# Surplus chunks of a sparse aggregation in buffers of their own, and one tile load placed earlier in a queue

## The chip, the cores and the metric

One core of a Trainium2 chip runs the whole program. The time is device time in microseconds (us) of one launch, the median of several; lower is better. The engines are PE (TensorE), DVE (VectorE), ACT (ScalarE), POOL (GpSimd) and SP (the queue that issues plain transfers). TensorE has two clock levels, 1.2 and 2.4 GHz; the profile gives the granted level as a share of the higher one.

## What is computed

One layer of a graph network over 6250 nodes with 512 features and 106250 edges that are sorted by target node. Per node it adds a global attention over all nodes, a sum over the node's edges, and a value projection, and normalises the result:

```python
Q = relu(x @ Wq + bq);  V = x @ Wv + bv
Q = relu(layer_norm(Q)); H = (row sum of Q)**2 scaled to angles
former = (cosQ @ (cosQ.T @ V) + sinQ @ (sinQ.T @ V)) / norm      # cosQ = Q*cos(H), sinQ = Q*sin(H)
gcn    = segment_sum((x @ Wg)[src] * dinv[src] * dinv[dst], dst) + bg
out    = relu(layer_norm(former + gcn + V) * gamma + beta)
result = layer_norm(x + out)
```

The change concerns the `segment_sum`, and a load of V in the part `cosQ.T @ V`, `sinQ.T @ V`.

## The kernel before

Nodes are cut into 49 tiles of 128 (the last has 106). The table `scaled_g` (x @ Wg times dinv) is written to memory first, up to about 330 us. After that the **edge sum of one tile is one round**, and each of the 49 rounds is interleaved, by code that is written out chunk by chunk, with a share of the dense work:

- rounds 0 to 16: the products with Wq and Wv (`qv_round`, three node tiles a round);
- rounds 17 to 28: the sweep `cosQ.T @ V` (`m_rounds`, four node tiles a round, `span` 4);
- rounds 29 to 36: the sweep `sinQ.T @ V` (six node tiles a round, `span` 3);
- rounds 37 to 48: the output (`out_round`, four node tiles a round).

A **chunk** is 128 edges. Their source rows (128 x 512 floats, 256 KB) are gathered from the table by an indirect transfer that POOL issues (line 430); ACT rounds them to a high part (`hi_ring`, line 498); DVE builds the 128 x 128 one-hot matrix of the targets (line 791) and subtracts the high part in place (line 795); PE adds two products to the tile's bank (lines 1140 and 1142). The rows lie in a ring of 9 buffers (`row_ring`), the high parts and one-hots in rings of 3. POOL may therefore run up to 9 chunks ahead of PE: before it gathers into a slot it waits until the chunk that used the slot was summed (`chunk_summed`).

Each tile gets 18 chunks. **Where a tile's edges touch a nineteenth, the surplus chunk is handled behind the 18** by a loop that each engine runs under `If(surplus > 0)`, with the chunk's bounds read from `schedule` into registers (lines 219 and 220). The number of surplus chunks comes from the graph. All engines use slot 0 of the same rings for it, so all four wait until chunk 17 of the tile is summed: POOL before it copies the index and gathers (lines 436 to 442), ACT before it rounds (503 to 507), DVE before it builds the one-hot (809 to 815). Each of the three then also waits for `extra_summed`, the end of the surplus chunk's products (1151 and 1153), before it goes on; for POOL that is ahead of the first gather of the next tile. PE closes the tile with a small product (line 1157), and its end is used below as the end of a round.

In the two sweeps SP loads tiles of V into two slots of `stage` (`v_load`, line 338; a slot is free when `m_split` of the tile two before is done). ACT scales such a tile at line 571 and DVE takes its low part at line 924. At the start of a round SP first issues `own_load` (line 305), the tile's own rows of the table, which waits until DVE used the last ones (`add_own`, line 802, behind chunk 16 of the round before); the round's loads of V stand behind it in the queue. Its first V tile is used behind chunk 2 (first sweep) or chunk 1 (second), the own rows behind chunk 16.

Of the kernel before, what the change touches and what calls it, by code (L numbers as in the profile page):

```python
# [10 lines left out]
U32 = mybir.dt.uint32  # L11
# [24 lines left out]
def build_layer(nc, x, src, dst, Wq, bq, Wv, bv, Wg, bg, gamma, beta, out):  # L36
# [33 lines left out]
    with ctx:  # L70
# [20 lines left out]
        bias = sb("bias", [P, 2, D], F32)  # L91
        src_cols = sb("src_cols", [P, COLS], U16)
# [151 lines left out]
        def _(sp):  # L244
# [95 lines left out]
            def v_loads(sweep, loops, steps, seq0):  # L340

                for i in range(0, loops):
                    own_load(i + seq0)
                    for j in range(steps):
                        if j == steps - 1:
                            combine_load(i + seq0)
                        v_load(i * steps + (1 + j + sweep * TILES), (1 + j + sweep) % 2, i * steps + (1 + j))
# [40 lines left out]
        def _(pool):  # L388
# [24 lines left out]
            def gather_tile(seq):  # L413
# [20 lines left out]
                with pool.If(surplus > 0):  # L434
                    first, end = surplus_range(pool, seq)
                    wait_apart(pool, s["chunk_summed"], done(chunk_number(seq, PER_TILE - 1)))
                    with pool.Fori(first + PER_TILE, end) as c:
                        had = pool.snap(extras_done)
                        pool.tensor_copy(index_slots[:, 0:1], column(src_cols, c))\
                            .then_inc(s["extra_indexed"], 1)  # L440
                        wait_apart(pool, s["extra_indexed"], had + (1 + LEAD))
                        pool.indirect_dma_start(
                            out=plain(row_ring[0]), out_offset=None, in_=table,
                            in_offset=bass.IndirectOffsetOnAxis(ap=index_slots[:, 0:1], axis=0)
                        ).then_inc(s["extra_landed"], 16)
                        pool.wait_ge(s["extra_summed"], had + 1)
                        pool.reg_add(extras_done, extras_done, 1)
# [6 lines left out]
        def _(act):  # L454
# [45 lines left out]
            def extra_chunks(seq, surplus):  # L500
                with act.If(surplus > 0):
                    first, end = surplus_range(act, seq)
                    wait_apart(act, s["chunk_summed"], done(chunk_number(seq, PER_TILE - 1)))
                    with act.Fori(first + PER_TILE, end):
                        had = act.snap(extras_done)
                        act.wait_ge(s["extra_landed"], had * 16 + 16)
                        act.copy(hi_ring[0], plain(row_ring[0])).then_inc(s["extra_rounded"], 1)
                        act.wait_ge(s["extra_summed"], had + 1)
                        act.reg_add(extras_done, extras_done, 1)
# [138 lines left out]
        def _(dve):  # L648
# [156 lines left out]
            def extra_chunks(seq, surplus):  # L805

                with dve.If(surplus > 0):
                    first, end = surplus_range(dve, seq)
                    wait_apart(dve, s["chunk_summed"], done(chunk_number(seq, PER_TILE - 1)))
                    with dve.Fori(first + PER_TILE, end) as c:  # L810
                        had = dve.snap(extras_done)
                        dve.tensor_scalar(one_hot[:, 0, :], node_id[:, :], float(seq * P), column(dst_cols, c),
                                          ALU.add, ALU.is_equal)
                        dve.wait_ge(s["extra_rounded"], had + 1)
                        dve.tensor_tensor(row_ring[0], plain(row_ring[0]), plain(hi_ring[0]), ALU.subtract)\
                            .then_inc(s["extra_split"], 1)
                        dve.wait_ge(s["extra_summed"], had + 1)
# [233 lines left out]
        def _(pe):  # L1051
            for name in ("g_x_turned", "g_summed", "bins_used", "chunk_summed", "gcn_summed", 
                         "v_summed", "q_summed", "m_summed", "o_turned", "o_normed", "o_products"):
                pe.sem_inc(s[name], LEAD)
            extras_done = pe.alloc_register("pe_extras")
# [89 lines left out]
            def end_tile(seq, surplus):  # L1145
                with pe.If(surplus > 0):
                    first, end = surplus_range(pe, seq)
                    with pe.Fori(first + PER_TILE, end):
                        had = pe.snap(extras_done)
                        pe.wait_ge(s["extra_split"], had + 1)  # L1150
                        pe.matmul(gcn_banks[seq % 2][:, :], one_hot[:, 0, :], hi_ring[0], start=False, stop=False,
                                  skip_group_check=True)
                        pe.matmul(gcn_banks[seq % 2][:, :], one_hot[:, 0, :], row_ring[0], start=False, stop=False,
# [169 lines left out]
```

## Time and profile before

| | us |
|---|---|
| median of 3 timed runs (2085.64 to 2096.47) | 2087.8 |
| the profiled execution | 2103.92 |
| its span, first to last instruction | 2102.1 |
| PE busy | 1761.2 (84%) |
| DVE busy | 1647.3 (78%) |
| POOL busy | 1025.1 (49%) |
| ACT busy | 878.0 (42%) |
| granted clock, mean share | 0.903 |

The busy shares are means over stages that differ. A round's own time is read from the ends of the closing products of two tiles, and the time lost in one from the engine's idle time in the timeline. In the rows below, an entry in square brackets is the idle time of the engine just before the instruction and what ended it.

### The profile page before, as it was taken

The page shows a single profiled execution, that of the slowest core. Times are in us where ns is not written, and L with a number is a line of the kernel's source. Part 1 is how long each engine was busy: PE and PEld are TensorE (multiplying, and loading weights), DVE is VectorE, ACT ScalarE, POOL GpSimd, SP SyncE. Part 2 cuts the span into 40 slices and gives each one's busy share as a digit, 9 for nine tenths or more (in the row PEclk, how much of TensorE's full clock was granted, in tenths as well). Part 3 has the DMA queues.
Part 4 walks back from the last instruction along what each step waited for, and adds up shares of the span by engine and source line. Part 5 has one row for each costly group of instructions (what it writes and reads, how often), then busy time and mean ns, then how long its engine had stood idle before and what let it go on. Part 6 is the DMA issues. An engine that isn't in the chain of part 4 may idle for free.

```text
span 2102.1 us, 28091 instructions
## 1 busy us (share of the span) xinstructions
PE 1761.2 (84%) x8385; PEld 1399.6 (67%) x8385; DVE 1647.3 (78%) x3589; ACT 878.0 (42%) x1593; POOL 1025.1 (49%) x1105
## 2 busy tenths in 40 slices
PE   3888837999979996979998889979898897997896
PEld 2666625777757774858776767757676776776775
DVE  6888865888858887857785678868798897997997
ACT  1222213555535555535553456645332332442432
POOL 0000006776647776666774758768342542542540
PEclk9999967999989998989998899989888888898998
DMA  3544477888858887666775768867564663763662
GB/s 131 166 165 160 167 292 229 268 281 289 285 171 286 278 277 221 195 185 216 231 233 163 211 188 251 265 190 246 162 197 124 205 185 117 215 191 114 208 199 84
DMA packets 179600, 433.20 MB, mean 206 GB/s; under 512 B 24558, under 2 KB 26218, under 8 KB 179432
## 3 DMA queue, kind: packets, MB, share of 16 engines
q0 software_dynamic: 71120, 233.10, 37.4%
q1 hardware_dynamic: 87180, 159.65, 22.3%
q10 hardware_dynamic: 21132, 38.50, 4.9%
q8 instruction: 70, 1.15, 0.2%
q14 instruction: 98, 0.80, 0.1%
HBM read 354.13 MB, written 77.03 MB: 205 GB/s over the span
## 4 chain that ended last, share of the span: by engine, by line
PE 45%; DVE 34%; issue 7%; DMA 5%; ACT 4%; POOL 2%; SPq 1%; POOLq 1%; DVEq 0%; ACTq 0%; another core or an unknown queue 0%
PE bank L1062 9%; PE bank L1063 9%; PE bank L1061 9%; PE bank L1140 8%; PE bank L1142 7%; DVE stage L748 5%; DVE split L795 4%; DMA split<-scaled_g,index_slots 3%; DVE bn_parts L984 3%; DVE stage L745 2%; ACT split L498 2%; DVE rows L795 2%; DVE one_hot L791 2%; DVE stage L1005 2%; DVE operands L758 1%
## 5 line engine op out<-in xcount | busy, mean ns | idle before, releaser
L430 POOL DMA_INDIRECT split<-scaled_g,index_slots x490 | 524.8, 1071 | 340.3 <-PE bank L1142 201.7
L1140 PE MATMUL bank<-split,one_hot 128*128 128x512 f32 x882 | 395.0, 448 | 168.2 <-DVE split L795 94.2
L430 POOL DMA_INDIRECT rows<-scaled_g,index_slots x392 | 420.5, 1073 | 224.5 <-PE bank L1142 116.8
L498 ACT CAST split<-split 128x512 fp32r<-128x512 f32 x490 | 299.0, 617 | 442.2 <-PE bank L1142 246.2
L795 DVE TENSOR_TENSOR split<-split 128x512 fp32r<-128x512 f32 x490 | 337.7, 689 | 89.8 <-ACT split L498 73.9
L498 ACT CAST split<-rows 128x512 fp32r<-128x512 f32 x392 | 240.5, 617 | 334.3 <-PE bank L1142 249.3
L791 DVE TENSOR_SCALAR one_hot<-node_id,dst_slots 128x128 fp32r<-128x128 f32 x882 | 251.8, 285 | 133.3 <-PE bank L1142 74.8
L1140 PEld LDWEIGHTS bank<-split,one_hot 128*128 128x128 f32 x882 | 174.9, 198 | 255.0 <-issue 105.5
L1061 PE MATMUL bank<-weights,operands 128*128 128x512 f32 x784 | 336.0, 429 | 3.6 <-issue 3.6
L1062 PE MATMUL bank<-weights,operands 128*128 128x512 f32 x784 | 327.7, 418 | 0.0
L1063 PE MATMUL bank<-weights,operands 128*128 128x512 f32 x784 | 324.5, 414 | 0.0
L795 DVE TENSOR_TENSOR rows<-rows,split 128x512 fp32r<-128x512 f32 x392 | 270.6, 690 | 43.1 <-ACT split L498 33.8
L1142 PE MATMUL bank<-split,one_hot 128*128 128x512 f32 x490 | 204.4, 417 | 0.0
L419 POOL COPY dst_slots<-dst_cols 128x18 f32 x49 | 14.6, 297 | 369.0 <-issue 368.2
L1061 PEld LDWEIGHTS bank<-weights,operands 128*128 128x128 f32 x784 | 160.8, 205 | 39.6 <-issue 3.6
L1063 PEld LDWEIGHTS bank<-weights,operands 128*128 128x128 f32 x784 | 159.3, 203 | 38.7
L1062 PEld LDWEIGHTS bank<-weights,operands 128*128 128x128 f32 x784 | 160.2, 204 | 33.8
L1061 PE MATMUL bank<-operands 128*128 128x512 f32 x392 | 163.2, 416 | 0.0
L1062 PE MATMUL bank<-operands 128*128 128x512 f32 x392 | 159.5, 407 | 0.0
L1063 PE MATMUL bank<-operands 128*128 128x512 f32 x392 | 159.1, 406 | 0.0
L1142 PE MATMUL bank<-rows,one_hot 128*128 128x512 f32 x392 | 158.4, 404 | 0.0
L748 DVE TENSOR_TENSOR stage<-iota_bf,combine 128x1152 bf16<-128x1152 bf16 x98 | 125.9, 1284 | 0.0
(195 smaller groups left out, 2858.6 us busy)
## 6 DMA issues: line engine op xcount, KB each, us to landing
turned_x<-operands SPq DMA_DIRECT2D x49, 512.0 KB, 3.3
operands<-turned_x SPq DMA_DIRECT2D x49, 512.0 KB
stage<-values SPq DMA_DIRECT2D x98, 256.0 KB
stage<-in_x SPq DMA_DIRECT2D x96, 256.0 KB, 3.6
scaled_g<-nodes SPq DMA_DIRECT2D x49, 256.0 KB, 3.5
own_rows<-scaled_g SPq DMA_DIRECT2D x49, 256.0 KB
values<-stage ACTq DMA_DIRECT2D x49, 256.0 KB
combine<-values SPq DMA_DIRECT2D x49, 256.0 KB
```

The lines of the kernel that those rows point to most:

```text
L430: pool.indirect_dma_start(out=plain(row_ring[k % RING]), out_offset=None, in_=table, in_offset=bass.IndirectOffsetOnAxis(ap=index_slots[:, ...
L498: act.copy(hi_ring[k % SPLIT], plain(row_ring[k % RING])).then_inc(s["chunk_rounded"], 1)
L745: dve.tensor_tensor(div_hot[half][:, 0:count, 0:TILES], iota_bf[:, 0:TILES].unsqueeze(1).to_broadcast([P, count, TILES]), cols(dst_div).un ...
L748: dve.tensor_tensor(mod_hot[half][:, 0:count, :], iota_bf[:, :].unsqueeze(1).to_broadcast([P, count, P]), cols(dst_mod).unsqueeze(2).to_br ...
L791: dve.tensor_scalar(one_hot[:, k % SPLIT, :], node_id[:, :], float(seq * P), column(dst_slots, seq % 2 * PER_TILE + k), ALU.add, ALU.is_eq ...
L795: dve.tensor_tensor(row_ring[k % RING], plain(row_ring[k % RING]), plain(hi_ring[k % SPLIT]), ALU.subtract)\
L984: link(dve.bn_stats(bn_parts[:, 0, :], data))
L1061: pe.matmul(out_ap, a_hi, b_hi, start=start and n == 0, stop=False, skip_group_check=True)
L1062: pe.matmul(out_ap, a_hi, b_lo, start=False, stop=False, skip_group_check=True)
L1063: last = pe.matmul(out_ap, a_lo, b_hi, start=False, stop=stop and n == len(pairs) - 1, skip_group_check=True)
L1140: pe.matmul(gcn_banks[seq % 2][:, :], one_hot[:, slot, :], hi_ring[slot], start=k == 0, stop=False, skip_group_check=True)
L1142: pe.matmul(gcn_banks[seq % 2][:, :], one_hot[:, slot, :], row_ring[k % RING], start=False, stop=False, skip_group_check=True).then_inc(s[ ...
```

## The change

The surplus chunk gets four buffers of its own: `extra_row` for the gathered rows, `extra_hi` for the high part, `extra_hot` for the one-hot and `extra_index` for the index. The wait for chunk 17 goes on POOL, ACT and DVE; instead each waits, before it writes such a buffer, until the surplus chunk before was summed (`extra_summed`, which starts at `LEAD` = 18 counts). The wait for the surplus chunk's own products at the end of the loop goes on all three. PE's two products read the new buffers. Second, in both sweeps `own_load` moves behind the round's first `v_load`.

```diff
             def v_loads(sweep, loops, steps, seq0):
                 for i in range(0, loops):
-                    own_load(i + seq0)
                     for j in range(steps):
+                        if j == 1:
+                            own_load(i + seq0)
                         if j == steps - 1:
                             combine_load(i + seq0)
...
                 with pool.If(surplus > 0):
                     first, end = surplus_range(pool, seq)
-                    wait_apart(pool, s["chunk_summed"], done(chunk_number(seq, PER_TILE - 1)))
                     with pool.Fori(first + PER_TILE, end) as c:
                         had = pool.snap(extras_done)
-                        pool.tensor_copy(index_slots[:, 0:1], column(src_cols, c))\
+                        wait_apart(pool, s["extra_summed"], had + LEAD)
+                        pool.tensor_copy(extra_index[:, :], column(src_cols, c))\
                             .then_inc(s["extra_indexed"], 1)
                         wait_apart(pool, s["extra_indexed"], had + (1 + LEAD))
                         pool.indirect_dma_start(
-                            out=plain(row_ring[0]), out_offset=None, in_=table,
-                            in_offset=bass.IndirectOffsetOnAxis(ap=index_slots[:, 0:1], axis=0)
+                            out=plain(extra_row[:, :]), out_offset=None, in_=table,
+                            in_offset=bass.IndirectOffsetOnAxis(ap=extra_index[:, :], axis=0)
                         ).then_inc(s["extra_landed"], 16)
-                        pool.wait_ge(s["extra_summed"], had + 1)
...
-                    wait_apart(act, s["chunk_summed"], done(chunk_number(seq, PER_TILE - 1)))
                     with act.Fori(first + PER_TILE, end):
                         had = act.snap(extras_done)
                         act.wait_ge(s["extra_landed"], had * 16 + 16)
-                        act.copy(hi_ring[0], plain(row_ring[0])).then_inc(s["extra_rounded"], 1)
-                        act.wait_ge(s["extra_summed"], had + 1)
+                        act.wait_ge(s["extra_summed"], had + LEAD)
+                        act.copy(extra_hi[:, :], plain(extra_row[:, :])).then_inc(s["extra_rounded"], 1)
...
-                    wait_apart(dve, s["chunk_summed"], done(chunk_number(seq, PER_TILE - 1)))
                     with dve.Fori(first + PER_TILE, end) as c:
                         had = dve.snap(extras_done)
-                        dve.tensor_scalar(one_hot[:, 0, :], node_id[:, :], float(seq * P), column(dst_cols, c),
+                        dve.wait_ge(s["extra_summed"], had + LEAD)
+                        dve.tensor_scalar(extra_hot[:, :], node_id[:, :], float(seq * P), column(dst_cols, c),
                                           ALU.add, ALU.is_equal)
                         dve.wait_ge(s["extra_rounded"], had + 1)
-                        dve.tensor_tensor(row_ring[0], plain(row_ring[0]), plain(hi_ring[0]), ALU.subtract)\
+                        dve.tensor_tensor(extra_row[:, :], plain(extra_row[:, :]), plain(extra_hi[:, :]), ALU.subtract)\
                             .then_inc(s["extra_split"], 1)
-                        dve.wait_ge(s["extra_summed"], had + 1)
```

On POOL, behind the 18 gathers of the first tile, the program before reads as follows (`L442` is the surplus gather, `L447` the wait behind it; the next tile's gathers follow):

```order
L437 ISA [waits chunk_summed,setup_done]
L437 UNCONDITIONAL_BRANCH
L437 ISA
L439 COPY index_slots<-src_cols 128x1
L209 REGISTER_ALU
L442 DMA split<-scaled_g,index_slots 128x512 [waits extra_indexed,setup_done]
L446 REGISTER_ALU
L447 ISA [waits extra_summed]
```

and in the changed program (four to five lines further down in the file):

```order
L441 ISA
L441 UNCONDITIONAL_BRANCH
L441 ISA
L444 ISA [waits extra_summed,setup_done]
L444 COPY extra_index<-src_cols 128x1
L213 REGISTER_ALU
L447 DMA extra_row<-scaled_g,extra_index 128x512 [waits extra_indexed,setup_done]
L451 ISA
```

The wait for `chunk_summed` ahead of the copy and the wait for `extra_summed` behind the gather are gone; one for `extra_summed` of the surplus chunk before stands ahead of the copy.

On SP, at the start of the first sweep, the program before has (`stage<-values` is a load of V, `own_rows` the own rows, `combine` a third load that stays where it is):

```order
L338 DMA stage<-values 128x512
L305 DMA own_rows<-scaled_g 128x512
L338 DMA stage<-values 128x512 x3
L310 DMA combine<-values 128x512
L338 DMA stage<-values 128x512
L305 DMA own_rows<-scaled_g 128x512
```

and the changed one:

```order
L342 DMA stage<-values 128x512 x2
L309 DMA own_rows<-scaled_g 128x512
L342 DMA stage<-values 128x512 x2
L314 DMA combine<-values 128x512
L342 DMA stage<-values 128x512 x2
L309 DMA own_rows<-scaled_g 128x512
```

The own rows changed places with the first of the round's loads of V; nothing else moved.

## Rows read from the trace of the kernel before

**Rows 1.** Timeline of PE, end of round 8 and start of round 9.
```profile
594.39 0.79 PE L1151 MATMUL bank<-split,one_hot 128*128 128x512 f32 x1 [5.99 <-DVE split L815]
...
602.95 0.77 PE L1140 MATMUL bank<-split,one_hot 128*128 128x512 f32 x1 [4.57 <-DVE split L795]
```

**Rows 2.** Chain that ended last, same stretch: start us, us, what.
```profile
589.70 3.27 DMA split<-scaled_g,index_slots
...
598.00 3.44 DMA split<-scaled_g,index_slots
```

**Rows 3.** Timeline of POOL, same stretch: the copy of the surplus chunk's index.
```profile
588.76 0.19 POOL L439 CAST index_slots<-src_cols 128x1 uint32 x1 [14.00 <-PE bank L1142]
```

**Rows 4.** Instructions of line 442: durations ns min/median/max, first and last start.
```profile
L442 POOL DMA_INDIRECT split<-scaled_g,index_slots x7: 956/956/958, 589.7 to 1928.1; - x7
...
DMA to landing us min/median/max: 3.3/3.4/4.0
```

**Rows 5.** Stretches: length, busy PE, PEld, DVE, ACT, POOL, clock, DMA; surplus round pairs.
```profile
556.28:632.46 76.18, 58.66 (x222) 44.72 (x222) 48.29 (x116) 31.27 (x61) 40.31 (x47) 0.87 0.66 211
...
sum 154.58, PE 120.21 PEld 99.30 DVE 92.38 ACT 61.90 POOL 85.92; mean PE 60.10 PEld 49.65 DVE 46.19 ACT 30.95 POOL 42.96
...
1343.94:1414.40 70.46, 56.24 (x222) 43.10 (x222) 49.67 (x104) 37.17 (x63) 44.65 (x48) 0.90 0.68 209
...
sum 322.81, PE 271.39 PEld 218.39 DVE 263.08 ACT 110.10 POOL 126.17; mean PE 90.46 PEld 72.80 DVE 87.69 ACT 36.70 POOL 42.06
```

**Rows 6.** Stretches of rounds without a surplus chunk.
```profile
sum 370.35, PE 344.49 PEld 270.53 DVE 304.43 ACT 199.64 POOL 264.74; mean PE 172.25 PEld 135.26 DVE 152.22 ACT 99.82 POOL 132.37
...
941.12:1112.76 171.64, 162.85 (x799) 136.45 (x800) 133.05 (x275) 91.23 (x156) 126.11 (x129) 0.92 0.73 224
...
1261.54:1343.94 82.40, 77.89 (x328) 60.28 (x329) 71.66 (x151) 52.48 (x89) 66.68 (x65) 1.00 0.81 252
...
1985.33:2076.41 91.08, 84.70 (x396) 69.44 (x396) 85.40 (x212) 34.93 (x67) 30.87 (x33) 0.91 0.55 172
```

**Rows 7.** Timeline of DVE, ends of rounds 45 (surplus) and 46 (none).
```profile
1930.54 0.29 DVE L812 TENSOR_SCALAR one_hot<-node_id,dst_cols 128x128 fp32r<-128x128 f32 x1 [1.49 <-issue]
1932.52 0.69 DVE L815 TENSOR_TENSOR split<-split 128x512 fp32r<-128x512 f32 x1 [1.69 <-ACT split L507]
...
1987.94 0.29 DVE L791 TENSOR_SCALAR one_hot<-node_id,dst_slots 128x128 fp32r<-128x128 f32 x1
...
1993.63 0.28 DVE L791 TENSOR_SCALAR one_hot<-node_id,dst_slots 128x128 fp32r<-128x128 f32 x1
```

**Rows 8.** Timeline of PE, ends of the same two rounds.
```profile
1933.27 0.79 PE L1151 MATMUL bank<-split,one_hot 128*128 128x512 f32 x1 [6.82 <-DVE split L815]
...
1991.20 0.63 PE L1140 MATMUL bank<-split,one_hot 128*128 128x512 f32 x1
```

**Rows 9.** Stretches: rounds 21 and 22 of the first sweep.
```profile
967.56:999.48 31.92, 29.61 (x134) 24.71 (x135) 21.93 (x47) 14.74 (x26) 21.54 (x23) 0.84 0.69 207
999.48:1025.47 25.99, 25.27 (x134) 21.24 (x135) 22.39 (x47) 15.61 (x27) 20.91 (x22) 1.00 0.77 242
```

**Rows 10.** Timelines of DVE, SP, ACT and PE around the start of round 21.
```profile
956.99 0.78 DVE L924 SCALAR_TENSOR_TENSOR operands<-stage,cos_sin,operands 128x512 fp32r<-128x512 f32 x1
...
966.01 0.32 SPq L305 DMA_DIRECT2D own_rows<-scaled_g  x1
966.37 0.91 SPq L338 DMA_DIRECT2D stage<-values  x2
...
972.40 0.72 ACT L571 ACTIVATE operands<-stage,cos_sin 128x512 fp32r<-128x512 f32 x1 [3.62 <-issue]
...
975.36 0.79 PE L1140 MATMUL bank<-split,one_hot 128*128 128x512 f32 x1 [2.31 <-issue]
```

**Rows 11.** Instructions of line 571: idle time ahead of them until a load landed.
```profile
  DMA stage<-values: 14.5, 9
```

**Rows 12.** Instructions of line 430, the gathers of the 18 chunks: ns min/median/max.
```profile
L430 POOL DMA_INDIRECT split<-scaled_g,index_slots x490: 940/957/1893, 322.0 to 2049.3; - x164
```

More of the change, by code:

```diff
@@ L91, in build_layer @@
         bias = sb("bias", [P, 2, D], F32)
+        extra_row = sb("extra_row", [P, D], F32R)
+        extra_hi = sb("extra_hi", [P, D], F32R)
+        extra_hot = sb("extra_hot", [P, P], F32R)
+        extra_index = sb("extra_index", [P, 1], U32)
         src_cols = sb("src_cols", [P, COLS], U16)
@@ L1054, in _ @@
                 pe.sem_inc(s[name], LEAD)
+            pe.sem_inc(s["extra_summed"], LEAD)
             extras_done = pe.alloc_register("pe_extras")
@@ L1150, in end_tile @@
                         pe.wait_ge(s["extra_split"], had + 1)
-                        pe.matmul(gcn_banks[seq % 2][:, :], one_hot[:, 0, :], hi_ring[0], start=False, stop=False,
+                        pe.matmul(gcn_banks[seq % 2][:, :], extra_hot[:, :], extra_hi[:, :], start=False, stop=False,
                                   skip_group_check=True)
-                        pe.matmul(gcn_banks[seq % 2][:, :], one_hot[:, 0, :], row_ring[0], start=False, stop=False,
+                        pe.matmul(gcn_banks[seq % 2][:, :], extra_hot[:, :], extra_row[:, :], start=False, stop=False,
                                   skip_group_check=True).then_inc(s["extra_summed"], 1)
```

## The prediction

> **What bounds the kernel now.** I read the timeline first, at the places where PE stands still for several us, and then a table of stretches cut at the ends of rounds. A surplus chunk leaves two pauses on PE. At the end of round 8 PE waits 5.99 us for the surplus chunk and at the start of round 9 another 4.57 us for the first ordinary one [rows 1]. The chain of waits says why: both hang on a gather that was issued only when everything before it was done, 3.27 and 3.44 us from issue to landing [rows 2]. POOL has by then stood still for 14.00 us [rows 3]: it gathered chunk 17 long before PE reached it and may not go on, so its lead of up to nine chunks is gone when the next tile starts. This happens seven times [rows 4]: in rounds 8, 18, 26, 33, 39, 42 and 45, one surplus chunk each.
>
> The stretches price it. The round with the surplus chunk and the one behind it take 76.18 us in the Wq/Wv rounds, 154.58 for the two pairs of the first sweep, 70.46 in the second sweep and 322.81 for the three pairs of the output [rows 5]. Rounds without one take, on average, 370.35/13 = 28.5, 171.64/6 = 28.6, 82.40/3 = 27.5 and 91.08/2 = 45.5 us [rows 6]. The excess is 76.18 - 57.0 = 19.2; 154.58 - 114.4 = 40.2; 70.46 - 54.9 = 15.5; 322.81 - 273.2 = 49.6. **Together 124.5 us.** It holds the pauses and what follows them: the granted clock is 0.87 in the first pair against 1.00 in undisturbed sweep rounds [rows 5, 6], so PE runs part of the pair at the 1.2 GHz level. With DVE at 85.40 of 91.08 us the output is bound by DVE, the other rounds by PE (77.89 of 82.40 in the second sweep) [rows 6].
>
> **The change, part one: what a surplus chunk still costs.** Its gather now stands right behind the tile's other 18 and waits only for the surplus chunk before, which lies at least three tiles back, so that wait is always over; the same holds for the new waits on ACT and DVE, and the next tile's gathers and chunks, queued behind them, are not held. The rows have landed and are rounded before DVE gets there (rounding is ACT work, and ACT is busy 52.48 of 82.40 us in the second sweep [rows 6]). POOL pays a copy and a gather, 0.19 + 0.96 us [rows 3, 4], and some waiting between them, out of its lead.
>
> Outside the output, four chunks: DVE adds the one-hot, 0.29, and the subtraction, 0.69 us [rows 7], before PE can add two products, a few tenths. That makes about 1.4 us each. Bounds: 0.5, if DVE's part hides behind PE's last products, and 2.9, if reading the chunk's bounds holds DVE up for the 1.49 us it took in round 45 [rows 7]. I take 1.4, because in round 8 PE and DVE were both done at nearly the same time. 4 x 1.4 = 5.6.
>
> In the output, three chunks: DVE has to finish other work behind chunk 17, then stands 1.49 us reading bounds, then needs 0.29 + 0.69: 2.5 us more than in a round without [rows 7]. PE can start the surplus products at 1930.54 + 0.98 = 1931.5 instead of 1933.27, so its pause shrinks from 6.82 only to about 5.1 us [rows 8]. In ordinary rounds PE uses this time for the next round's first products, which now come after the surplus chunk: round 46 ends at 1985.33 [rows 6], and PE reaches chunk 0 of round 47 at 1991.20 [rows 8], 5.9 us later. After the change that is 1931.5 + 0.8 for the surplus products + 5.9, and with another 0.8 for chunk 0 (an L1151 at the lower clock shows 0.79 [rows 8]) its buffers are free at 1939.0. DVE wants them, for chunk 3, 5.7 us after its own start into the round (1987.94 to 1993.63 [rows 7]), so at 1931.5 + 5.7 = 1937.2, and waits 1.8 us. 2.5 + 1.8 = 4.3 each; bounds 2.5 (no such wait) and 7 (PE's pause of 5.1 and this wait). 3 x 4.3 = 13.
>
> So of 124.5 us some 19 stay (bounds 10 and 33) and **106 go**.
>
> One rule of the Trainium skill speaks against this part. The gathers alone take a median of 957 ns at POOL, among DVE's work [rows 12], and the surplus gathers, issued while DVE stood still, 956 [rows 4]. The Trainium skill (SBUF — State Buffer, section SBUF: two separate sides) says that a transfer issued from GpSimd can starve, since some VectorE operations lock GpSimd out while it writes the descriptors; its example grows from about 620 to about 3100 ns. By that factor of five, as an estimate, a gather moved into busy time would cost 3.8 us more, 27 us in all; by the rows it costs nothing more, and I go by the rows.
>
> **Part two: the load of V ahead of the own rows.** In round 21 ACT waits 3.62 us for its first V tile, and PE then 2.31 us [rows 10]. SP issued the load at 966.37, behind the own rows, although its slot was free when DVE's step of 956.99 ended [rows 10]. Put first it goes out some 8 us sooner. That round took 31.92 us, the next, with little of the wait, 25.99, at a clock of 0.84 against 1.00 [rows 9]; so a pause of 2.3 us costs 5.9 with what the clock gives up. Such waits are counted nine times, 14.5 us in all, on ACT [rows 11]. Round 23 looks like round 21, round 24 shows half, the rest little. I take 5.9 x 2 + 1.3 = **13 us**. Bounds: nothing gained, or 5 lost, if PE pauses elsewhere instead; and 22, if the four surplus rounds of the first sweep also come down from 28.6 to 26.4. The own rows are used behind chunk 16, a round later, and lose nothing by standing second; the load that now stands second or later still waits as before.
>
> **The sum.** 106 + 13 = 119 us. The profiled execution took 2103.92 us (span 2102.1, 1.8 around it), so a profile after should show about 1985. The timed median is 16 us below the profile. The pauses come from the graph, which is the same in both, so I take 119 off the median: **1969 us**, a ratio of 0.943.
>
> **The rivals.**
>
> *POOL is late.* Once the pauses are gone, the rounds ask for gathers as fast as POOL can issue them: it is busy 66.68 of 82.40 us in the second sweep [rows 6], and each issue adds gaps that are not in this figure. If the lead of nine chunks does not cover the extra 2 us, PE pauses again behind each surplus chunk outside the output, at round 21's price of 5.9: 4 x 5.9 = 24, so 1993. Against it: POOL stands waiting for PE in most rounds, which means that its lead is full. The rule of the Trainium skill (SBUF — State Buffer, as above) would end near there, at 1969 + 27 = 1996; it shares this chance.
>
> *The change frees less than it says.* If POOL's next gathers stay tied to the end of the tile, the second pause, about half of the excess, remains: 119 - 50, so 2019. The order of POOL's program speaks against it; nothing between the surplus gather and the next tile waits for PE any more.
>
> *The clock gives more.* If the pairs, and the rounds behind them, run like the best rounds (26 us in the first sweep, clock 1.00 [rows 9]), some 25 more go: 1944.
>
> *Slower.* One mechanism could end there: 20 sweep rounds get 256 KB earlier, while gathers run and the DMA engines are already busy 0.77 of the time [rows 9]. A gather that lands late stops PE like the late V tile did. At 5.9 us in each of the 20 rounds the loss is 118 and the gain is gone; from about 6.5 us a round the kernel is slower, and at 7 it takes 2109. The Trainium skill (DMA: Bandwidth & Descriptors, section Issuing engines are not separate DMA queues) says that transfers of all issuing engines share the same 16 DMA engines and interleave. Against it: the bytes stay the same, and today two loads of V and the own rows go out within 1.3 us of each other [rows 10], which is the worse bunch.
>
> **How the numbers follow.** Forecast 0.70; POOL late 0.12 (1993); clock gives more 0.09 (1944); frees less 0.05 (2019); slower 0.04 (2109). The unknowns of the forecast alone (residue 10 to 33, part two -5 to 22) give 1951 to 2001. The range 1942 to 2001 takes in the forecast, POOL late and the better clock, and leaves 0.09 out, about what an error in the sizes adds to. Half a per cent, 10 us, is about what a measurement of this kernel can tell from no change. Faster by more: 0.95, all but the last case and a bit of the one before; within: 0.01; slower: 0.04.
>
> **What would show it.** In the profile after, POOL's gather of the surplus chunk should follow the tile's 18th gather by about 2 us, with no idle time of 14 us ahead of it; the pause at the end of rounds 8, 18, 26 and 33 should be under 2 us, at the end of 39, 42 and 45 about 5, and none of over 2 us should stand at the start of the next rounds. The pairs should take about 58, 117 in sum (less by part two), 56 and 286 in sum. Waits of ACT for V tiles (14.5 us) should be nearly gone, with rounds 21 and 23 near 26 us. Pauses at other places in the same rounds, POOL without any wait for PE, or late gathers in the sweeps would make the prediction wrong.

## The result and the profile after

The changed kernel takes **2009.77 us** (median of 8 runs, 2003.03 to 2013.14) where the kernel before takes 2089.26 on the same chip: a ratio of 0.962, 95% interval 0.9598 to 0.9641. It saves 79.5 us; the forecast was 119. The profiled execution took 2005.68 us, with a span of 2003.3.

The mechanism can be seen at once. Timeline of POOL in the changed kernel, around the surplus chunk of round 8 (start us, us, engine, line, operation, tiles, idle time ahead):

```profile
568.13 0.95 POOL L435 DMA_INDIRECT rows<-scaled_g,index_slots  x1 [0.31 <-issue]
569.50 0.19 POOL L444 CAST extra_index<-src_cols 128x1 uint32 x1 [0.42 <-issue]
570.43 1.63 POOL L447 DMA_INDIRECT extra_row<-scaled_g,extra_index  x1 [0.75 <-issue]
572.06 0.28 POOL L424 COPY dst_slots<-dst_cols 128x18 f32 x1
...
573.20 1.34 POOL L435 DMA_INDIRECT split<-scaled_g,index_slots  x1 [0.27 <-POOL index_slots L430]
```

The surplus gather follows the tile's 18th by 2.3 us, and POOL, which stood 14.00 us at this place [rows 3], goes on with the next tile. Timeline of PE in the changed kernel, at the surplus products (line 1154 is the first of them, 1160 closes the tile, 1143 is chunk 0 of the next) of round 8 and then of the three output rounds:

```profile
580.61 0.49 PE L1154 MATMUL bank<-extra_hi,extra_hot 128*128 128x512 f32 x1 [1.29 <-issue]
580.93 0.40 PE L1156 MATMUL bank<-extra_row,extra_hot 128*128 128x512 f32 x1
581.17 0.17 PE L1160 MATMUL bank<-zeros_r,ident_r 128*128 128x8 f32 x1
...
582.67 0.39 PE L1143 MATMUL bank<-split,one_hot 128*128 128x512 f32 x1
...
1548.25 0.80 PE L1154 MATMUL bank<-extra_hi,extra_hot 128*128 128x512 f32 x1 [4.56 <-DVE extra_row L818]
...
1694.12 0.80 PE L1154 MATMUL bank<-extra_hi,extra_hot 128*128 128x512 f32 x1 [5.04 <-DVE extra_row L818]
...
1836.37 0.80 PE L1154 MATMUL bank<-extra_hi,extra_hot 128*128 128x512 f32 x1 [5.05 <-DVE extra_row L818]
```

The 5.99 us at the end of round 8 have become 1.29, and the 4.57 us at the start of round 9 are gone [rows 1]. In the output the 6.82 us of [rows 8] have become 4.56 to 5.05.

Timeline of DVE at the last of these, to be read beside [rows 7]: it finishes the layer norm's work behind chunk 17 (line 987), stands 1.50 us at the place where its program reads the chunk's bounds, does the surplus chunk's two steps (lines 815 and 818), and 6 us later waits 2.57 us for PE to give back chunk buffers:

```profile
1833.74 0.18 DVE L987 BATCH_NORM_AGGREGATE stats<-bn_parts 128x2 f32<-128x6 f32 x1
1835.42 0.28 DVE L815 TENSOR_SCALAR extra_hot<-node_id,dst_cols 128x128 fp32r<-128x128 f32 x1 [1.50 <-issue]
1835.63 0.68 DVE L818 TENSOR_TENSOR extra_row<-extra_row,extra_hi 128x512 fp32r<-128x512 f32 x1
...
1844.56 0.29 DVE L794 TENSOR_SCALAR one_hot<-node_id,dst_slots 128x128 fp32r<-128x128 f32 x1 [2.57 <-PE bank L1145]
```

Stretches of the changed kernel: the pairs, as in [rows 5], then rounds 20 to 25, which have no surplus chunk [rows 6], and of these rounds 21 and 23 [rows 9] (start and end, length, busy PE, PEld, DVE, ACT, POOL, granted clock, DMA share, GB/s):

```profile
553.38:609.40 56.02, 52.33 (x221) 40.71 (x222) 47.56 (x115) 31.09 (x61) 41.55 (x45) 1.00 0.86 281
...
sum 111.32, PE 105.89 PEld 88.47 DVE 90.69 ACT 62.73 POOL 87.54; mean PE 52.95 PEld 44.24 DVE 45.34 ACT 31.36 POOL 43.77
...
1276.65:1334.44 57.79, 52.59 (x221) 40.58 (x222) 48.69 (x104) 35.95 (x61) 45.83 (x47) 1.00 0.80 251
...
sum 293.15, PE 260.81 PEld 211.89 DVE 260.06 ACT 109.28 POOL 125.56; mean PE 86.94 PEld 70.63 DVE 86.69 ACT 36.43 POOL 41.85
...
900.24:1071.37 171.13, 158.35 (x800) 132.94 (x799) 133.36 (x279) 91.49 (x156) 130.26 (x135) 0.95 0.77 235
...
925.20:956.59 31.39, 26.71 (x135) 21.93 (x134) 21.68 (x46) 15.14 (x26) 23.54 (x27) 0.98 0.78 249
984.12:1009.69 25.57, 24.89 (x135) 21.13 (x135) 22.14 (x48) 15.30 (x27) 20.78 (x21) 1.00 0.79 238
```

The pairs come down by 20.2, 43.3, 12.7 and 29.7 us: 105.8 in this pair of profiles, which is what part one was forecast to give. Rounds 20 to 25, where part two should have shown, took 171.64 and take 171.13: round 21 is as long as it was, round 23 came down from 32.1 to 25.57, and round 24 went up from 28.5 to 31.9. Yet the waits of ACT for V tiles [rows 11] are gone. The instructions of the line that scales them have none:

```profile
L574 ACT ACTIVATE operands<-stage,cos_sin x98: 714/720/724, 812.7 to 1387.3; 128x512 fp32r<-128x512 f32 x98
its engine sat idle before it (us, times) until:
who waited for it (us, times):
```

So two questions were open: why 105.8 us fewer in the pairs come out as 79.5 in the time, and why part two gives nothing.

### The profile page after: what moved, and what is told of

The parts are those of the page before. It is cut to its first block, busy times and chain, and to the rows that moved or that the text cites. A ratio compares the mean times of both kernels' runs of the same rounds, so it can differ in the third digit from the quotient of the medians.

```text
span 2003.3 us, 28085 instructions
## 1 busy us (share of the span) xinstructions
PE 1718.3 (86%) x8385; PEld 1366.2 (68%) x8385; DVE 1642.1 (82%) x3589; ACT 878.1 (44%) x1593; POOL 1033.1 (52%) x1105
## 4 chain that ended last, share of the span: by engine, by line
PE 47%; DVE 35%; issue 5%; ACT 4%; DMA 4%; POOL 1%; another core or an unknown queue 1%; SPq 1%; DVEq 1%; ACTq 0%; POOLq 0%
PE bank L1065 10%; PE bank L1066 10%; PE bank L1064 9%; PE bank L1143 8%; PE bank L1145 7%; DVE stage L751 6%; DVE split L798 4%; DVE bn_parts L986 3%; DVE stage L748 2%; DVE rows L798 2%; DMA split<-scaled_g,index_slots 2%; DVE one_hot L794 2%; ACT split L502 2%; DVE stage L1007 2%; DVE stage L1008 2%
## 5 line engine op out<-in xcount | busy, mean ns | idle before, releaser
L435 POOL DMA_INDIRECT split<-scaled_g,index_slots x490 | 531.6, 1085 | 382.8 <-PE bank L1145 247.0
L1143 PE MATMUL bank<-split,one_hot 128*128 128x512 f32 x882 | 389.8, 442 | 139.3 <-DVE split L798 69.9
L1064 PE MATMUL bank<-weights,operands 128*128 128x512 f32 x784 | 328.8, 419 | 3.6 <-issue 3.6
L1065 PE MATMUL bank<-weights,operands 128*128 128x512 f32 x784 | 320.7, 409 | 0.0
L1066 PE MATMUL bank<-weights,operands 128*128 128x512 f32 x784 | 320.3, 409 | 0.0
L1145 PE MATMUL bank<-split,one_hot 128*128 128x512 f32 x490 | 198.4, 405 | 0.0
L1064 PEld LDWEIGHTS bank<-weights,operands 128*128 128x128 f32 x784 | 156.6, 200 | 39.3 <-issue 3.6
L1066 PEld LDWEIGHTS bank<-weights,operands 128*128 128x128 f32 x784 | 155.2, 198 | 36.7
L1065 PEld LDWEIGHTS bank<-weights,operands 128*128 128x128 f32 x784 | 156.4, 200 | 34.3
L1064 PE MATMUL bank<-operands 128*128 128x512 f32 x392 | 158.2, 404 | 0.0
L1065 PE MATMUL bank<-operands 128*128 128x512 f32 x392 | 155.5, 397 | 0.0
L1066 PE MATMUL bank<-operands 128*128 128x512 f32 x392 | 155.4, 396 | 0.0
```

What stands on the lines that cost most here:

```text
L435: pool.indirect_dma_start(out=plain(row_ring[k % RING]), out_offset=None, in_=table, in_offset=bass.IndirectOffsetOnAxis(ap=index_slots[:, ...
L1064: pe.matmul(out_ap, a_hi, b_hi, start=start and n == 0, stop=False, skip_group_check=True)
L1065: pe.matmul(out_ap, a_hi, b_lo, start=False, stop=False, skip_group_check=True)
L1066: last = pe.matmul(out_ap, a_lo, b_hi, start=False, stop=stop and n == len(pairs) - 1, skip_group_check=True)
L1143: pe.matmul(gcn_banks[seq % 2][:, :], one_hot[:, slot, :], hi_ring[slot], start=k == 0, stop=False, skip_group_check=True)
L1145: pe.matmul(gcn_banks[seq % 2][:, :], one_hot[:, slot, :], row_ring[k % RING], start=False, stop=False, skip_group_check=True).then_inc(s[ ...
```

## The experiments

Ratios are to the kernel before, run on the same chip, with 95% intervals. "After" is the changed kernel.

**Each part alone.** e1 has the buffers without the load's new place; e2 has the load's new place alone.

```diff
 # e1: after, with
                 for i in range(0, loops):
+                    own_load(i + seq0)
                     for j in range(steps):
-                        if j == 1:
-                            own_load(i + seq0)
 # e2: before, with the opposite edit
```

> The surplus chunk's own buffers alone; the own rows stay ahead of the round's loads of V. Theory A (both parts act as in the sum, each short of it): 106 us of the 119 belong to this part, so about two thirds of that measured, near 2018, and the changed kernel lies some 8 us below it. Theory B (the load order brings nothing, all of the gain is this part's): 2010, the changed kernel's own time, within 5 us.

> The load of V ahead of the own rows alone, surplus chunks as before. Theory A: 13 us off 2089, so 2076. Theory B: within 4 us of 2089; ACT's waits for V tiles go from 14.5 us to nearly nothing, and PE pauses or lower clock elsewhere in the sweep rounds take their place.

e1 took 2020.13 us, 0.9631 (0.9601 to 0.9662): the whole gain by the middle of its interval, whose upper end still touches the 0.966 of theory A (2018 of 2089). e2 decides between the theories: 2102.59 us, 1.0021 (0.9991 to 1.0051), where theory A had 0.994. Its ACT has no waits for V either. Part two does what it says and does not pay its 13 us.

**The excess, measured.** e3 is the kernel before, e4 the changed one, with the count of surplus chunks set to zero, so that the seven chunks are left out.

```diff
-            dve.tensor_tensor(col[0:TILES, 3:4], col[0:TILES, 1:2], col[0:TILES, 2:3], ALU.subtract)\
+            dve.tensor_tensor(col[0:TILES, 3:4], col[0:TILES, 2:3], col[0:TILES, 2:3], ALU.subtract)\
                 .then_inc(s["ranges_ready"], 1)
```

> The kernel before with the number of surplus chunks set to zero in every tile, so that the seven surplus chunks are left out of the sums. It prices the whole excess. Theory A (124.5 us, as read from the stretches of one profile): 1965. Theory B (that profile was an execution 15 us above the median, and part of its excess was clock that went down there by chance): 90 to 105 us, so 1985 to 1999.

> The changed kernel with the number of surplus chunks set to zero, so that the seven are left out. Its distance to the changed kernel is what a surplus chunk still costs. By the prediction's terms 19 us (4.3 in each output round, 1.4 elsewhere): 1991. If the cost left is the reason for the miss, 40 us or more: 1970 or less. If the excess was over-read, 10 to 20 us: 1990 to 2000, and the same as the kernel before without surplus chunks.

e3 took 1996.96 us, 0.9529 (0.9499 to 0.9559): seven surplus chunks cost the kernel before 4.7%, some 98 us (92 to 105), not 124.5. e4 took 1995.78, 0.9532 (0.9494 to 0.957): what they still cost after the change is 0.962 - 0.953 = 0.9%, about 18 us (some 9 to 27 by the two intervals), where the forecast had 19. e1 against e3, on one chip and both without part two, gives 0.9631 - 0.9529 = 1.0%, 21 us.

**The kernel before, profiled again.** e7 and e8 are the kernel before with nothing edited.

> The kernel before, unchanged, profiled once more. Theory 1 (the profile of before that the forecast was read from had 15 to 20 us more in its surplus pairs than a usual execution, by where the granted clock happened to fall): the seven surplus pairs add up to about 606 us, as in the kernel with part two alone, against 624 there; the pair of rounds 26 and 27 takes 71 to 75 us instead of 82.9; span near 2090. Theory 2 (every execution is like that profile, and part two alone took the difference out of the pairs): 620 us or more in the pairs, and 80 or more for rounds 26 and 27.

> The kernel before, unchanged, profiled a third time. As for the second profile: by theory 1 the seven surplus pairs add up to about 606 us, by theory 2 to 620 or more. Rounds 20 to 25 of the first sweep, which have no surplus chunk, took 171.6 us in the first profile and 171.1 in that of the changed kernel: if the load of V put first is worth the 13 us of the forecast, a mean over these profiles of before should stand about 8 us over that of the kernels with the load first; if it is worth nothing, within 3 us.

They took 2083.75 and 2099.52 us, one execution each. The pair of rounds 26 and 27 in the first profile (columns as above; the granted clock is the third number from the end):

```profile
1112.76:1195.62 82.86, 64.14 (x269) 52.96 (x270) 46.56 (x95) 30.94 (x54) 43.16 (x51) 0.79 0.58 177
```

The same pair in the second profile of before (e7):

```profile
1097.24:1169.78 72.54, 56.98 (x269) 47.12 (x270) 45.37 (x96) 31.54 (x54) 43.38 (x48) 0.86 0.63 189
```

And in the third (e8):

```profile
1106.62:1176.06 69.44, 55.70 (x270) 46.34 (x270) 45.45 (x96) 31.27 (x54) 41.79 (x46) 0.88 0.62 190
```

The same instructions take 69 to 83 us. The two big pauses are alike in all three (6.1 us at the end of round 26, 5.4 or 5.5 at the start of round 27); the clock and the smaller pauses differ. Of the 13.4 us between the first profile and the third, PE's matmuls take 8.4 (64.14 against 55.70 us busy) and its idle time the other 5.0. The largest of the smaller pauses stands early in round 26 of the first profile; at that place the second has one of 0.61 us and the third none:

```profile
1126.32 0.50 PE L1140 MATMUL bank<-split,one_hot 128*128 128x512 f32 x1 [2.32 <-DVE rows L795]
```

Whether the smaller pauses brought the clock down or came with it was not tested. Lengths of the stretches in all profiles (us; "plain" is the sum of twelve sweep rounds without a surplus chunk: 20 to 25, 28, 30 to 32, 35 and 36):

| kernel | QV pair | first sweep | second sweep | output | all pairs | plain |
|---|---|---|---|---|---|---|
| before, first profile | 76.2 | 154.6 | 70.5 | 322.8 | 624.0 | 334.6 |
| before, second (e7) | 72.7 | 143.4 | 72.0 | 321.8 | 609.9 | 329.1 |
| before, third (e8) | 74.3 | 138.6 | 71.3 | 323.5 | 607.8 | 339.7 |
| part two alone (e2) | 72.2 | 141.1 | 69.6 | 323.1 | 606.0 | 341.2 |
| before, no surplus (e3) | 56.7 | 115.0 | 55.0 | 276.8 | 503.6 | 343.5 |
| after, no surplus (e4) | 55.9 | 112.4 | 58.1 | 279.5 | 505.8 | 339.9 |
| after | 56.0 | 111.3 | 57.8 | 293.2 | 518.3 | 336.8 |
| part one alone (e1) | 56.3 | 117.5 | 58.9 | 290.9 | 523.5 | 344.2 |

The three later profiles with surplus chunks as before agree within 4 us, and the first stands 16 us over their mean of 607.9. Against e3 and e4 (504.7 on average) the excess is 103 us, near the 98 that the time shows. So the 105.8 us of the first pair of profiles hold 16 that the other profiles with surplus chunks as before do not show: against those three the pairs lose 84 us (e1) to 90 (after). The 5 to 10 us between that and the 79.5 of the time are not accounted for; the plain rounds alone differ by up to 15 us between these profiles. A long execution need not have its excess in the pairs: e8 took 2099.52 us, nearly as long as the first profile's 2103.92, with 607.8 in the pairs.

Rounds 20 to 25 take 171.6, 167.5 and 171.3 us in the three profiles of before, 170.1 in the mean, and 168.3 in the mean of five with the load of V first (after 171.1, e2 170.6, e4 171.1, e5 165.8, e6 163.1): 1.8 apart, within the 3 of the expectation for nothing gained. With every profile but e9's (below) counted, the means are 171.8 (seven with the own rows first) and 168.2 (six with the load of V first) for these rounds, 3.6 apart, and 338.0 and 336.6 for all twelve plain rounds. As profiles of one kind differ by up to 10 us in rounds 20 to 25, this neither shows a gain of a few us nor rules it out.

**Which wait costs what.** e6 is the changed kernel with the surplus gather waiting for chunk 17 again, but nothing waiting behind it.

```diff
                     first, end = surplus_range(pool, seq)
+                    wait_apart(pool, s["chunk_summed"], done(chunk_number(seq, PER_TILE - 1)))
                     with pool.Fori(first + PER_TILE, end) as c:
```

> The changed kernel with buffers of its own for the surplus chunk, but its gather waits for the tile's chunk 17 again, as before the change; only the wait behind the surplus chunk is gone. Theory 1 (two causes of about equal size: the surplus gather is late, and the next tile's gathers are late behind it): PE stands about 6 us at the end of rounds 8, 18, 26 and 33 again, but 1 to 2 us at the start of the next rounds, where it stood 4.5 to 5.4; about half of the 80 us gained is lost, a ratio near 0.98. Theory 2 (the buffer and the wait behind the surplus chunk were all that mattered): 0.962 as in the changed kernel. Theory 3 (POOL's stop at chunk 17 is all that mattered): back at 1.00.

2049.46 us, 0.982 (0.9794 to 0.9845): half of the gain, as theory 1 had it. Timeline of POOL in e6, around the surplus chunk of round 8:

```profile
584.32 0.19 POOL L445 CAST extra_index<-src_cols 128x1 uint32 x1 [12.65 <-PE bank L1146]
585.26 0.96 POOL L448 DMA_INDIRECT extra_row<-scaled_g,extra_index  x1 [0.75 <-POOL extra_index L445]
...
587.39 0.97 POOL L435 DMA_INDIRECT split<-scaled_g,index_slots  x1 [0.56 <-POOL index_slots L430]
```

Timeline of PE in e6, the surplus products of rounds 8 and 45:

```profile
590.13 0.79 PE L1155 MATMUL bank<-extra_hi,extra_hot 128*128 128x512 f32 x1 [6.31 <-DVE extra_row L819]
...
1871.81 0.80 PE L1155 MATMUL bank<-extra_hi,extra_hot 128*128 128x512 f32 x1 [6.79 <-DVE extra_row L819]
```

The pause at the end of the round is back, and with the next tile's first gather 2.1 us behind the surplus one (8.3 in [rows 2]) there is no pause of a microsecond at the start of round 9. The pairs outside the output take 266.2 us (225.1 after, 284 to 288 in the later profiles of before), those in the output 295.7 (293.2 after, 323 before). So outside the output the late surplus gather makes most of the loss. In the output the pause is only 1.7 us longer than after the change, and most of the gain comes from what is let go behind the surplus chunk. The profiled execution of e6, 2036.43 us, is 13 us under its median, so these stretches may show the loss too small.

e6 lets go three engines at once, POOL, ACT and DVE. Timeline of DVE in the kernel before, at the start of round 46, shows which of them it waited for:

```profile
1936.16 0.29 DVE L791 TENSOR_SCALAR one_hot<-node_id,dst_slots 128x128 fp32r<-128x128 f32 x1 [2.95 <-POOL dst_slots L419]
1940.92 0.69 DVE L795 TENSOR_TENSOR split<-split 128x512 fp32r<-128x512 f32 x1 [4.47 <-ACT split L498]
```

Timeline of ACT, the rounding that the second of these waits for:

```profile
1940.27 0.62 ACT L498 CAST split<-split 128x512 fp32r<-128x512 f32 x1 [7.78 <-DMA split<-scaled_g,index_slots]
```

Both waits end with work that POOL does behind the surplus chunk: its copy of the next tile's targets (line 419) and the next tile's first gather. In e6 the second is 1.14 us and the first is gone:

```profile
1871.67 0.28 DVE L795 TENSOR_SCALAR one_hot<-node_id,dst_slots 128x128 fp32r<-128x128 f32 x1
1873.09 0.69 DVE L799 TENSOR_TENSOR split<-split 128x512 fp32r<-128x512 f32 x1 [1.14 <-ACT split L503]
```

So in the output most of the gain goes by POOL's wait, as far as these rows show it; no run takes away the waits of ACT and DVE alone.

**The rest in the output.** e5 is the changed kernel, but DVE and ACT do the surplus chunk right behind chunk 17, ahead of the layer norm's step.

```diff
 # out_round, on DVE and likewise on ACT
                         chunk_step(i + OUT_SEQ, k)
+                    if summing and k == PER_TILE - 1:
+                        extra_chunks(i + OUT_SEQ, surplus)
                     for n, j, at in in_flight(k, i, OUT_STEPS, 4):
...
-                if summing:
-                    extra_chunks(i + OUT_SEQ, surplus)
```

> The changed kernel, with one difference in the output rounds: DVE and ACT do their part for the surplus chunk right behind their part for chunk 17, ahead of the layer norm's steps that stand at the same place. Theory 1 (the surplus chunk's rest in the output comes from DVE's order: PE stands 5 us until DVE gets to it, and DVE later waits 1.8 us for PE): the pause of PE ahead of the surplus products falls from 5.0 to about 2 us, the three output pairs (293.1 us in the changed kernel's profile) lose about 2 us each, 5 to 6 in all, the time about 0.3% under the changed kernel's: a ratio of 0.959. Theory 2 (DVE is the bound there and its work is the same in any order): the pause falls too, but the pairs stay within 1 us each and the ratio at 0.962.

1989.65 us, 0.952 (0.9494 to 0.9545), more than theory 1 hoped for. Stretches of e5, the sum of the output pairs:

```profile
sum 278.01, PE 258.79 PEld 210.70 DVE 258.00 ACT 108.35 POOL 129.05; mean PE 86.26 PEld 70.23 DVE 86.00 ACT 36.12 POOL 43.02
```

Timeline of DVE in e5, its last surplus chunk, and chunk 3 of the next round, where DVE used to wait:

```profile
1819.90 0.28 DVE L815 TENSOR_SCALAR extra_hot<-node_id,dst_cols 128x128 fp32r<-128x128 f32 x1 [0.73 <-issue]
...
1829.97 0.29 DVE L794 TENSOR_SCALAR one_hot<-node_id,dst_slots 128x128 fp32r<-128x128 f32 x1
```

Timeline of PE in e5, the same surplus chunk:

```profile
1821.79 0.79 PE L1154 MATMUL bank<-extra_hi,extra_hot 128*128 128x512 f32 x1 [1.84 <-DVE extra_row L818]
```

PE's pause falls from 5.05 to 1.84 us; DVE's wait for chunk buffers, 2.57 us at 1844.56 in the changed kernel, is gone, and the wait at the reading of the bounds is 0.73 us instead of 1.50. That is 0.77 + 2.57 = 3.3 us at this chunk and by the same rows of the other two some 9 to 10 us in all, of the 15.1 by which the output pairs are shorter than the changed kernel's; what makes up the other 5 was not separated. The pairs stand where they stand without any surplus chunk (276.8 and 279.5). This version beats both kernels.

**The V wait, doubled and more.** e9 is the changed kernel with the first load of V in each sweep round held until the tile before is combined.

```diff
                         if j == steps - 1:
                             combine_load(i + seq0)
+                        if j == 0:
+                            sp.wait_ge(s["gcn_combined"], done(i + seq0 - 1))
                         v_load(...)
```

> The changed kernel, but the first load of V in each of the 20 rounds of the two sweeps also waits until DVE has combined the tile before, some 3 us into the round, so it goes out about 4 us later than in the kernel before, instead of 8 us sooner. Theory 1 (the forecast's: a late V tile stops PE and costs 2.5 times the pause with what the clock gives up): ACT's waits for V grow from 14.5 us in the kernel before to 70 to 100, and the kernel gets 70 to 175 us slower than the changed one, a ratio of 1.00 or more. Theory 2 (PE has enough chunk products queued that a V tile late by some us reaches it only in part, and what it loses there comes out of pauses that it has anyway): ACT waits as much, the time rises by less than 40 us, a ratio under 0.982.

2083.56 us, 0.9922 (0.9889 to 0.9954): 3.0% or 63 us slower than after, between the two theories. The loads behind it in SP's queue, the own rows among them, go out later too; no wait for the own rows shows in the profile. Instructions of e9's line that scales V on ACT, with the idle time ahead of them (total us, times):

```profile
L576 ACT ACTIVATE operands<-stage,cos_sin x98: 714/722/728, 821.0 to 1466.2; 128x512 fp32r<-128x512 f32 x98
its engine sat idle before it (us, times) until:
  DMA stage<-values: 93.5, 20
```

Timeline of PE in e9, one of its pauses behind them:

```profile
1055.07 0.79 PE L1145 MATMUL bank<-split,one_hot 128*128 128x512 f32 x1 [4.22 <-DVE split L800]
```

In all 20 rounds V is late by 4.7 us on average, and that costs 63/93.5 = 0.7 us for each us that ACT waits. A late V tile is a real cost, but the forecast's rate, 5.9 us for a wait of 3.62, is 1.6. Where the waits are short even 0.7 seems too much. Both kernels without surplus chunks take the same time, though in e3, with the load in its old place, ACT waits for V twice as long as in the first profile of before, and in e4 not at all. The wait of e3's line that scales V:

```profile
  DMA stage<-values: 29.2, 13
```

At 0.7 that would be 20 us; the two ratios, 0.9529 and 0.9532, leave room for some 10.

**Part two in the better version.** e10 is e5 with the own rows loaded first again; e11 and e12 are e5 and e10 once more, side by side on one chip.

> The kernel with the new order in the output rounds (0.952), with the own rows loaded first again, as before the change, so without part two. Theory 1 (part two gives nothing, as part two alone and part one alone had it): 0.952 within 0.003. Theory 2 (part two pays once no other pause covers it, by up to the 13 us of the forecast): 0.955 to 0.958.

> The kernel with the new order in the output rounds, load of V first, beside the same kernel with the own rows first, on one chip; on two chips they took 0.952 and 0.9553 of the time before, with intervals that overlap. Theory 1 (part two gives nothing): both within 0.002 of each other, about 0.953. Theory 2 (part two gives some 7 us once the surplus chunk no longer covers it): this one 0.003 or more below the other.

> The same kernel with the own rows loaded first, as before the change, on the same chip. Theory 1: within 0.002 of the kernel with the load of V first, about 0.953. Theory 2: 0.003 or more above it.

e10 took 2005.00 us, 0.9553 (0.9516 to 0.959). e11 2003.11, 0.9537 (0.9507 to 0.9566). e12 2008.33, 0.9558 (0.9525 to 0.959). Of the two on one chip the one with the load of V first is 5 us faster, 0.0021, which lies between the theories and inside both intervals. In ratios, the five comparisons of a kernel with part two against the same without are +0.0021 (e2 against before), -0.0011 (after against e1), +0.0003 (e4 against e3), -0.0033 (e5 against e10) and -0.0021 (e11 against e12): -0.0008 on average, some 2 us. Whether it is worth these 2 us or 5 or none stays open; 13 it is not.

## Why the forecast missed

By its own steps:

1. **What bounds the kernel, and what the change takes away: right.** The pauses stood where the forecast saw them, and for the reason it gave. e6 separates the late surplus gather from what was held behind the surplus chunk: with the gather alone held back, half of the gain is lost.

2. **"Together 124.5 us": too large by 26; by the time the excess is 98 (e3).** Some 16 us of it were in the first profile only (624.0 us in the pairs against 607.9 in three others). About 5 came from the reference: the forecast set 499.5 us for the same rounds without surplus, and e3 and e4 take 504.7, mostly because an output round takes 46.1 (276.8/6) to 46.6 (279.5/6) us and not the 45.5 of [rows 6]. The last 5 are within the interval of the time.

3. **"The pauses come from the graph, which is the same in both, so I take 119 off the median": this is the step that let the 16 us through.** The pauses are the same in every execution. What follows them is not: with the same pauses the pair of rounds 26 and 27 took 82.9, 72.5 and 69.4 us at a granted clock of 0.79, 0.86 and 0.88. The profile stood 16 us over the median, the forecast saw that, and did not ask whether those 16 us were in the very stretches that it was about to price. Nor did the range hold anything for it: its upper end, 2001, was added up from the residue and part two alone, and the 124.5 stood in it without an error.

4. **What a surplus chunk still costs, 19 us: right in sum.** 18 us by the time (0.9%), 16 by the pairs (518.3 and 523.5, against 504.7). The split was a little off. Outside the output it is between nothing and 6 us (225.1 and 232.7, against 226.7 and 226.4), forecast 5.6; in the output 14 (292 on average against 278), forecast 13. There DVE's wait for PE's buffers was foreseen at 1.8 us and is 2.4 to 2.6. DVE's own 2.5 us, which the forecast took as its lower bound for the output, hold for this order only: in the four profiles with the new order (e5, e10, e11, e12) the output pairs take 277.9 to 282.1 us, where they take 276.8 and 279.5 without any surplus chunk.

5. **Part two, "5.9 x 2 + 1.3 = 13 us": nothing, or a few us.** The wait went, the time did not. The step that failed is "so a pause of 2.3 us costs 5.9", the difference of rounds 21 and 22 in one profile. Round 21 took 29.0 us in e7, where ACT has no wait for V in it, 29.9 in e8, where it has one of 2.8 us, and 31.4 after the change, where it has none: rounds of 25 to 32 us are common in every kernel here, and the pause of 2.3 us explained the length of that one only by its place. e9 gives the price where the wait is long and in every round, 0.7 us for each us of ACT's wait. Which work covers the short waits was not tested. The forecast also read the waits too small: the 14.5 us of [rows 11] leave out the 3.62 us of round 21, which that view counts as "issue". The loads' own view (line 338) has them all, by who waited (us, times):

```profile
  ACT operands L571: 18.1, 10
```

6. **The sum.** 98 - 18, and nothing to 2 for part two, is 80 to 82, measured 79.5. The missing 39.5 us are 26 from step 2 and 13 from step 5. The 18 comes from the changed kernel's own time, so that this sum closes is no further evidence; by the stretches, the pairs lose 84 to 90 us.

7. **The rivals.** None of the four mechanisms is what happened; that the time lies between two of theirs, 1993 and 2019, is chance. POOL is not late: no pause of over 1.3 us stands ahead of the surplus products outside the output. The next tile's gathers did come free; e6, which ties the surplus gather alone, took 2049 us. The clock gave no more: rounds 20 to 25 stand at 0.95 (0.92 before) and are as long as they were. Nothing in the sweeps got slower from the earlier load: e2 is within 0.5% of before. The rule of the Trainium skill that spoke against the change (SBUF — State Buffer, section SBUF: two separate sides), that a GpSimd-issued transfer may starve beside VectorE's work, shows here in a small way, if at all. The surplus gathers now run among DVE's work, and the instructions of their line are

```profile
L447 POOL DMA_INDIRECT extra_row<-scaled_g,extra_index x7: 956/1063/1626, 570.4 to 1817.3; - x7
```

ns at least, in the median and at most, where all seven took 956 to 958 before [rows 4]. Even if each took 1626, that would be 7 x 0.67 = 4.7 us out of POOL's lead, not the 27 of the five-fold growth; and whether DVE's work is what made them longer was not tested.

## What to carry to other kernels

A stretch that is priced from one profile needs a second profile of the same kernel first, above all where that profile's own time is off the median: the excess over the median may sit in the very stretch. The range needs a term for it. The price of a stretch is better taken by leaving its work out (e3) than by subtracting neighbouring rounds, and a rate of "so much per us of pause" from two rounds is not a rate. When a chunk gets buffers of its own, its steps can also be moved in each engine's order, and the place ahead of long work that nobody waits for is the cheap one: here it gave another 17 to 21 us (e11, e5).

## What was not expected of the hardware

The granted clock differs between executions of one program: 0.79, 0.86 and 0.88 over the same two rounds, which took 82.9, 72.5 and 69.4 us. Where its program reads a surplus chunk's bounds, DVE stands 1.50 us behind the layer norm's last step in round 45, and 0.73 us behind chunk 17's subtraction in e5 (1.51 at both other chunks of the output, and 0.75 and 1.12 in e5); that it is the reads that take this time is read from the program's order, and why it differs was not tested.
